# The weights, the output projection, the first norm and the gated layer in one block

**Profile.** The page is one execution under the profiler, slowest core; times in us unless marked ns, Lnnn a source line. Parts: engine busy times, 40 slices in busy tenths (PEclk is TensorE's granted clock), DMA queues, the critical chain, the costliest instruction groups (busy, mean ns, idle before and its releaser), DMA issues. The chain is left out here.

```text
span 3654.5 us, 67295 instructions
## 1 busy us (share of the span) xinstructions
PE 3093.8 (85%) x22820; PEld 1725.1 (47%) x22821; DVE 2528.3 (69%) x6769; ACT 1738.5 (48%) x2072; POOL 1445.1 (40%) x745
## 2 busy tenths in 40 slices
PE   3619999999999999999953378887999996999997
PEld 1301333333333333333313244444666665999995
DVE  5739999999999999999516767773555554333334
ACT  2300788888888888888861112221222222211112
POOL 2320677877777878777850000000001102111110
PEclk8855999999999999999986689998999997999998
DMA  2852333333443333333013100003000003555555
GB/s 77 225 148 55 83 86 86 87 87 86 87 86 85 84 85 81 84 84 84 31 27 62 34 18 18 11 0 108 13 13 18 20 13 119 186 177 184 179 181 184
DMA packets 197622, 308.68 MB, mean 84 GB/s; under 512 B 86224, under 2 KB 142384, under 8 KB 195184
## 3 DMA queue, kind: packets, MB, share of 16 engines
q1 hardware_dynamic: 188576, 282.09, 29.6%
q0 software_dynamic: 7632, 22.16, 1.7%
q10 hardware_dynamic: 1152, 1.05, 0.1%
HBM read 238.91 MB, written 62.13 MB: 82 GB/s over the span
## 5 line engine op out<-in xcount | busy, mean ns | idle before, releaser
L702 DVE CUSTOM_DVE_ANT_0 ps_r<-ps_r,toep 128x512 f32<-128x512 f32 x2048 | 1353.0, 717 | 129.3 <-PE ps_r L635 89.2
L791 ACT ACTIVATE prob<-ps_s,csc 128x1024 f32<-128x1024 f32 x768 | 831.1, 1120 | 142.3 <-PE ps_s L657 120.6
L635 PE MATMUL ps_r<-p 96*128 96x512 bf16 x2048 | 740.5, 400 | 89.0 <-DMA p<-scr_scratch 74.8
L749 POOL TENSOR_TENSOR tb<-tb,toep 128x1024 f32<-128x1024 f32 x256 | 606.6, 2369 | 407.6 <-ACT tb L781 369.4
L657 PE MATMUL ps_s<-p 120*128 120x512 bf16 (+1 forms) x2048 | 610.7, 380 | 32.7 <-ACT tb L781 25.7
L752 POOL TENSOR_TENSOR tb<-tb,mb 128x1024 f32<-128x1024 f32 x256 | 605.7, 2366 | 20.1
L673 PE MATMUL ps_o<-prob,vp 128*32 128x256 f32 x8192 | 548.2, 385 | 1.9 <-ACT prob L788 1.5
L635 PEld LDWEIGHTS ps_r<-p 96*128 96x128 bf16 x2048 | 197.6, 97 | 562.6 <-DVE mp L702 341.5
L781 ACT ACTIVATE tb<-ps_s 128x1024 f32<-128x1024 f32 x256 | 263.7, 1030 | 174.7 <-PE ps_s L657 173.3
L673 PEld LDWEIGHTS ps_o<-prob,vp 128*32 128x32 f32 x8192 | 213.6, 109 | 270.2 <-issue 177.8
L657 PEld LDWEIGHTS ps_s<-p 120*128 120x128 bf16 (+1 forms) x2048 | 189.3, 98 | 244.6 <-ACT tb L781 63.8
(11 more groups left out here) (304 smaller groups left out, 3263.0 us busy)
## 6 DMA issues: line engine op xcount, KB each, us to landing
moe_w<-in_W_dram SPq DMA_DIRECT2D x79, 1024.0 KB, 11.8
p<-scr_scratch SPq DMA_DIRECT2D x288, 192.0 KB
mb<-mrow_scratch SPq DMA_DIRECT2D x16, 2048.0 KB, 8.3
scr_scratch<-part SPq DMA_DIRECT2D x64, 384.0 KB, 6.0
p<-scr_scratch SPq DMA_DIRECT2D x96, 128.0 KB
moe_pt<-slots_scratch SPq DMA_DIRECT2D x72, 132.0 KB, 2.1
vscr_scratch<-vsb SPq DMA_DIRECT2D x2, 4096.0 KB, 15.9
vp<-vscr_scratch SPq DMA_DIRECT2D x16, 512.0 KB, 22.9
```

Of the source, the lines that this page charges most:

```text
L635: pe.matmul(ps_r[:, bank, :], buf[:, hh, 0, qt * P:(qt + 1) * P], buf[:, hh, 1, kc * CH:(kc + 1) * CH], start=True, stop=True)\
L702: dve.tensor_tensor_reduce(ps_r[:, bank, :], ps_r[:, bank, :], toep[:, col:col + CH], 1.0, -3.0e38, ALU.mult, ALU.max, mp[:, whose.par, hh ...
L749: pool.tensor_tensor(tb[:, k % DIAGS], tb[:, k % DIAGS], toep[:, col:col + CH].unsqueeze(1) .broadcast_to([P, 2, CH]), ALU.mult).then_inc( ...
L791: act.activation(prob[:, n % RING], ps_s[:, mine % 2], ACT.Exp, scale=csc[:, qb * TB + kb:qb * TB + kb + 1]).then_inc(s["exp"], 1)
```

**Timings so far.**

| what | us |
|---|---|
| median of three runs (3662.7 to 3696.2) | 3683.9 |
| profiled execution: time, span | 3656.2, 3654.5 |
| last DVE operation of the attention ends (start 1888.96, 0.29 long) | 1889.3 |
| first DVE operation on the weights starts | 1904.1 |
| last normalization of the gated layer ends (start 2468.39, 1.38 long) | 2469.8 |
| the nine quantizing operations on a chunk, 128x1024: sum of their means | 8.3 |
| the nine on a tile's hidden rows, 128x704: sum of their means | 6.1 |
| residual sum, statistics, aggregate and normalization of a tile on DVE | 0.42, 0.41, 0.16, 0.41 |

**Computes.**

```python
x = _layernorm(x + out @ Wo.T + bo)

def fp4_quant_dequant(x):              # the last dim in blocks of 16
    scale = jnp.maximum(jnp.max(jnp.abs(xb), axis=-1, keepdims=True) / 6.0, 1e-12)
    idx = jnp.searchsorted(_MID, jnp.abs(xb / scale))
    return (_GRID[idx] * jnp.sign(xb / scale) * scale).reshape(shape)

def fp4_linear(x, w):
    return jnp.einsum('bsk,nk->bsn', fp4_quant_dequant(x), fp4_quant_dequant(w))

h = _silu(fp4_linear(x, w_gate)) * fp4_linear(x, w_up)
x = _layernorm(x + fp4_linear(h, w_down))
...
```

**Patch.** The three blocks become one, `stage_dense`, written out for all tiles, so that its waits compare with constants. The projection of tile i + 8 and one third of the quantizing of the next chunk's rows are put into step i of the gated layer. PE adds both residuals to its sums by a product with the identity. POOL adds the bias to the input. ACT copies the sums out of PSUM and normalizes (`Identity` with a scale and a bias per row), where DVE did it before; DVE keeps the statistics and makes the scale and the bias from the roots. ACT, not DVE, copies the turned weights. ps_u has one buffer instead of two, and the bank of the turned hidden rows two instead of one. The quantizing, unchanged in its nine operations, is cut into steps that can be interleaved.

```diff
-def quantize(dve, done, base, x, out, scale, inv, v, m):
-    ...
+QSTEPS = ((0, 3), (3, 6), (6, 9), (9, 9))
+
+def quantize_step(dve, done, base, k, x, out, scale, inv, v, m):
+    if k:
+        dve.wait_ge(done, up_to(base + k))
+    if k == 0:
+        dve.tensor_reduce(scale, blocks(x), AX.X, ALU.max, apply_absolute_value=True).then_inc(done, 1)
+    ...
-def stage_ffn_weights(nc, g, a):
-    ...
-def normalize(dve, s, k, x, out, st, mv, rstd):
-    ...
-def stage_attention_out(nc, g, a):
-    ...
-def stage_ffn(nc, g, a):
-    ...
+def stage_dense(nc, g, a):
+    ...
+        ps_u = ctx.enter_context(nc.psum_tensor("ps_du", [P, 3 * CH], F32))
+        ps_t = ctx.enter_context(nc.psum_tensor("ps_dt", [P, 2, CH], F32))
+        ps_d = ctx.enter_context(nc.psum_tensor("ps_dd", [P, CH], F32))
+        ps_y = ctx.enter_context(nc.psum_tensor("ps_dy", [P, CH], F32))
+        ps_a = ctx.enter_context(nc.psum_tensor("ps_da", [P, CH], F32))
+        cuts = [(0, CH), (CH, 2 * CH), (2 * CH, 2 * F)]
+        ...
+                for which, n in enumerate(("w_gate", "w_up")):
+                    sp.dma_start(wn[which * P // 2:(which + 1) * P // 2, :],
+                                 a[n].rearrange("(p r) k -> p (r k)", r=WROWS)).then_inc(sw["load"], 16)
+                sp.dma_start(bo[:], a["bo"].partition_broadcast(P)).then_inc(s["w"], 16)
+                load(0)
+                sp.dma_start(wo[:], a["WoT"].rearrange("(c p) n -> p c n", p=P)).then_inc(s["w"], 16)
+                sp.wait_ge(sw["load"], up_to(32))
+                sp.dma_start(wd[:].rearrange("p (c f) -> p c f", c=KC),
+                             a["w_down"].rearrange("(c p) f -> p c f", p=P)).then_inc(sw["load"], 16)
+                load(1)
+                for c in range(2, CHUNKS):
+                    sp.wait_ge(s["y"], up_to((c - 1) * TPC))
+                    load(c)
+            ...
+                    pool.tensor_tensor(x[:, c % 2], x[:, c % 2], bo[:].unsqueeze(1).broadcast_to([P, TPC, D]), ALU.add)\
+                        .then_inc(s["xb"], 1)
+            ...
+                def out_rows(k, turned):
+                    c, t = divmod(k, TPC)
+                    pe.wait_ge(s["zc"], up_to(k))
+                    pe.wait_ge(s["xsev"], up_to(2 * turned))
+                    pe.wait_ge(s["xb"], up_to(c + 1))
+                    pe.matmul(ps_y[:, 0:D], ident[:], x[:, c % 2, t, :], start=True, stop=False)
+                    pe.wait_ge(s["aev"], up_to(k + 1))
+                    for kc in range(KC):
+                        mm = pe.matmul(ps_y[:, 0:D], aT[:, k % 2, kc, :], wo[:, kc, :], start=False, stop=(kc == KC - 1))
+                    mm.then_inc(s["y"], 1)
+
+                def turn_rows(c, done):
+                    pe.wait_ge(s["qa"], up_to(QS * (c + 1)))
+                    for kc in range(KC):
+                        if kc == 0:
+                            pe.wait_ge(s["aev"], up_to(done))
+                        else:
+                            pe.wait_ge(s["zc"], up_to(done))
+                        for t in range(TPC):
+                            mm = pe.transpose((ps_y if kc else ps_a)[:, t * P:(t + 1) * P],
+                                              xq[:, t * D + kc * P:t * D + (kc + 1) * P], ident[:])
+                        mm.then_inc(s["qtr"], 1)
+
+                def up(i):
+                    c, t = divmod(i, TPC)
+                    pe.wait_ge(s["h"], up_to(i))
+                    pe.wait_ge(s["xsev"], up_to(2 * (c + 1)))
+                    for kc in range(KC):
+                        for lo, hi in cuts:
+                            mm = pe.matmul(ps_u[:, lo:hi], xs[:, c % 2, kc, t * P:(t + 1) * P], wgu[:, kc, lo:hi],
+                                           start=(kc == 0), stop=(kc == KC - 1), skip_group_check=True)
+                    mm.then_inc(s["up"], 1)
+
+                ...
+                def down(i):
+                    pe.wait_ge(s["zd"], up_to(i))
+                    pe.matmul(ps_d[:, 0:D], ident[:], x1[:, i, :], start=True, stop=False)
+                    for f in range(FT):
+                        if f % (FT // 2) == 0:
+                            pe.wait_ge(s["trev"], up_to(2 * i + f // (FT // 2) + 1))
+                        mm = pe.matmul(ps_d[:, 0:D], hT[0:rows_of(f), i % 2, f, :], wdn[0:rows_of(f), f, :],
+                                       start=False, stop=(f == FT - 1))
+                    mm.then_inc(s["down"], 1)
+
+                ...
+                for i in range(NT):
+                    c, t = divmod(i, TPC)
+                    turned = min(CHUNKS, c + 1 + (t == TPC - 1))
+                    if t == TPC - 1 and c + 1 < CHUNKS:
+                        turn_rows(c + 1, min(NT, i + FAR))
+                    if i + FAR < NT:
+                        turn_heads(i + FAR, turned)
+                    if t < TPC - 1 and i + 1 < NT:
+                        up(i + 1)
+                    if i:
+                        turn_hidden(i - 1)
+                    if i + FAR < NT:
+                        out_rows(i + FAR, turned)
+                    if t == TPC - 1 and i + 1 < NT:
+                        up(i + 1)
+                    if i:
+                        down(i - 1)
+                turn_hidden(NT - 1)
+                down(NT - 1)
+            ...
+                def norm_z(c):
+                    act.wait_ge(s["zneg"], up_to(2 * c + 2))
+                    for t in range(TPC):
+                        act.activation(x1[:, c * TPC + t, :], z[:, c % 2, t, :], ACT.Identity, bias=nz[:, t:t + 1],
+                                       scale=rz[:, t:t + 1]).then_inc(s["znorm"], 1)
+
+                ...
+                for i in range(NT):
+                    c, t = divmod(i, TPC)
+                    if t == 0:
+                        if c + 1 < CHUNKS:
+                            root_z(c + 1)
+                        if c >= 2:
+                            root_d(c - 2)
+                        if c + 1 < CHUNKS:
+                            norm_z(c + 1)
+                    if t == TPC - 1 and c + 1 < CHUNKS:
+                        rows(c + 1)
+                    if i + FAR < NT:
+                        heads(i + FAR)
+                    if t < TPC - 1 and i + 1 < NT:
+                        silu(i + 1)
+                    if i:
+                        hidden(i - 1)
+                    if i + FAR < NT:
+                        kept(i + FAR)
+                    if t == TPC - 1 and i + 1 < NT:
+                        silu(i + 1)
+                    if t == 0 and c >= 2:
+                        norm_d(c - 2)
+                    if i:
+                        summed(i - 1)
+            ...
+                for k in range(3):
+                    weigh(k, 0)
+                for k in range(TPC):
+                    stats_z(k)
+                gather_z(0)
+                for k in range(3, 6):
+                    weigh(k, 0)
+                invert_z(0)
+                for k in range(6, QS):
+                    weigh(k, 0)
+                for k in range(QS):
+                    quantize_rows(0, k)
+                for k in range(QS):
+                    weigh(k, 1)
+                for k in range(TPC, 2 * TPC):
+                    stats_z(k)
+                for i in range(NT):
+                    c, t = divmod(i, TPC)
+                    dve.wait_ge(s["silu"], up_to(i + 1))
+                    dve.wait_ge(s["q"], up_to(QS * i))
+                    dve.tensor_tensor(h[:], sg[:, i % 2], ps_u[:, F:2 * F], ALU.mult).then_inc(s["h"], 1)
+                    if i >= 2:
+                        stats_d(i - 2)
+                    if i and i - 1 + FAR < NT:
+                        stats_z(i - 1 + FAR)
+                    if t == 0 and c + 1 < CHUNKS:
+                        gather_z(c + 1)
+                    if t == 0 and c >= 2:
+                        gather_d(c - 2)
+                    dve.wait_ge(s["h"], up_to(i + 1))
+                    for k in range(QS):
+                        quantize_hidden(i, k)
+                        if k == 4 and t == 0:
+                            if c + 1 < CHUNKS:
+                                invert_z(c + 1)
+                            if c >= 2:
+                                invert_d(c - 2)
+                    if c + 1 < CHUNKS:
+                        for k in range(*QSTEPS[t]):
+                            quantize_rows(c + 1, k)
+                stats_d(NT - 2)
+                stats_d(NT - 1)
+                for c in range(CHUNKS - 2, CHUNKS):
+                    gather_d(c)
+                    invert_d(c)
```

More of the change, by code:

```diff
@@ new lines, in quantize_step @@
+    if k == 0:
+        dve.tensor_reduce(scale, blocks(x), AX.X, ALU.max, apply_absolute_value=True).then_inc(done, 1)
+    elif k == 1:
+        dve.tensor_scalar(scale, scale, 1.0 / 6.0, 1e-12, ALU.mult, ALU.max).then_inc(done, 1)
+    elif k == 2:
+        dve.reciprocal(inv, scale).then_inc(done, 1)
+    elif k == 3:
```

(174 more changed lines are left out.)

417 lines of the change are left out of this document (86 added, 331 removed).

**Outcome.** Faster: a run takes 3.8% less time than it did.

The kernel took 3539.4 us (median of four runs, 3536.4 to 3543.7) against 3680.2 us before: a ratio of 0.962, with a 95% interval of 0.957 to 0.967. Over all of its runs the kernel before lies in two groups, 3650 to 3663 and 3676 to 3701 us, and its profiled execution (3656.2 us) belongs to the lower one, 24 us under the median, so the two profiled executions differ by only 3654.5 - 3537.7 = 117 us of span. The traces divide these 117.

A forecast was written before the change was run, and what follows sets the result against it. PE was taken to set the step: 12.4 us each, 397 us, plus 85 ahead and 8 behind, gave 490 against 580, 90 us saved. Predicted 3595 us, between 3555 and 3640 in 8 of 10 cases.

The forecast's parts named there:

- the projection's own stretch ends: Output projection: folded with first norm and rows' quantizing into the gated layer's 32 steps, ending its separate 142 us.
- the steps grow: Gated layer: PE's work per tile goes from 8.9 to 11.3 us; a step, 10.5 us before, takes 12.4.
- part of the weights' 78 us: Loading and quantizing of weights ahead of the projection: part of its 78 us comes to lie over the first chunk.
- 12.4 us for each of 32 steps: Interleaved gated steps: PE's 11.3 us plus waits, 12.4 us a step, 397 us in all.
- 11.3 us of PE's work: Each step: PE's 8.9 us per tile plus residual product, three projection products and four transposes, together about 2.4.
- waits of some 3 us per chunk: Steps: ACT waits for roots at a chunk's first tile, PE for transposed rows at its last, some 3 us per chunk.
- the forecast's 490 us: Replaced blocks: 397 us of steps, 85 ahead and 8 behind, 490 against 580 us before.
- The 85 us ahead of the first h: Ahead of the gated steps: 85 us until the first gated product h.
- PE sets the step: Interleaved steps: PE's 11.3 us exceeds DVE's 9.9 busy, 10.5 with gaps, so PE bounds each step.
- 90 us: Replaced blocks: the saving forecast, 490 against 580 us.
- the way to lose: New ring: PE waits so often its clock falls to 0.65, a step takes over 16 us, kernel 3720; slower by over 1% 0.04.
- a saving on DVE: Each step: residual sum and normalization leave DVE (0.8 us); rows' quantizing (2.1) and second norm's statistics (0.6) come in.

**Why the forecast had the direction right and the size too small.**

**The main cause.** The output projection no longer stands ahead of the gated layer as a stretch in which PE and DVE wait for each other. Until the first gated product it was 235.6 us before and 78.6 us after, and the steps grew by only 30 us, from 344.9 to 374.7. Kernels between the two divide this into four parts. In this order they are, by medians, with the change of the replaced blocks in the traces in brackets: 43 us (25.6) from constants and an order of PE and ACT that lets the projection of the next chunk run during the quantizing of this one (3637.1 us, of which the order alone is 23 against the same kernel with constants); 46 us (49.5) from the single block in two passes (3591.3 us); 36 us (29.2) from the residual sums on PE and the norms on ACT (3555.8 us); and 16 us (22.9) from laying the projection into the gated steps (3539.4 us). The first median is larger than its stretch because the median of before lies 24 us above its profile, which no trace explains. The second part is a bundle of which 16 us lie ahead of the first h and 33 in the steps; what in it gave how much was not measured. The sizes hold for this order: given back to DVE in the interleaved steps, the same sums and norms cost 29 us (38 in the blocks).

**Right: the projection's own stretch ends, the steps grow.** The forecast said that 142 us of projection and part of the weights' 78 us would leave the path, and that each step would carry more. It read the projection as badly filled: PE worked 15.9 of 50 us there at a granted clock of 0.65. After the change PE was busy 43.0 of a chunk's 47.0 us at 1.00. This agrees with the Trainium skill, "Perfetto Trace Analysis", Optimization Strategy, which says that where the most-contended engine changes over time, interleaving the regimes may help, in addition to optimizing within each. Here the second half of that sentence weighed more: with both passes kept apart but each well ordered the kernel took 3555.8 us, and the interleaving itself gave the last 16 (22.9 in the blocks).

**Wrong: PE's work in the step, and how often it was paid.** The forecast took 12.4 us for each of 32 steps: 11.3 us of PE's work and 1.1 us of waits. (It named waits of some 3 us per chunk, 0.75 per step; the other 0.35 has no term of its own.) From the first h to the last the 31 intervals took 352.3 us where that makes 31 x 12.4 = 384.4. PE worked 318.8 us of them, against 31 x 11.3 = 350.3, and waited 33.5, against 34.1. So the waits came out as taken, and the 32 us are PE's work. Two things are in it. The work per tile was read where the clock was not full. These are two chunks of the gated layer before, four tiles each (stretch, its length, busy us and instructions of PE, PEld, DVE, ACT and POOL, granted clock, DMA share, GB/s):

```profile
2248.82:2289.68 40.86, 34.33 (x120) 19.93 (x120) 32.73 (x57) 9.57 (x20) 2.03 (x2) 1.00 0.04 13
...
2330.62:2373.97 43.35, 36.82 (x120) 21.57 (x120) 32.73 (x57) 9.58 (x20) 2.03 (x2) 0.92 0.03 12
```

At a granted clock of 1.00 PE worked 34.33 us, 8.6 per tile, at 0.92 it worked 36.82; the forecast took 8.9. At 1.00, where the new steps stood, a full chunk has 42.99 us of work, 10.7 per step, so what came in is (42.99 - 34.33) / 4 = 2.2 us per step and not 2.4. And the sum charged all of it to all 32 steps, although eight of the 32 tiles are projected before the first step: PE worked 37.4 us in the first chunk of steps, 38.7 in the one that had no projection left, and 27.7 in the last three steps, against 45.2 and 33.9 in the sum. These 32 us are most of the 37 by which the forecast's 490 us exceeded the measured 453.3. The 85 us ahead of the first h came out as 78.6, 6 us less, and what it had behind the last h, one step and 8 us, 20.4 together, as 22.4.

**Wrong: "PE sets the step".** With the two norms moved back to DVE and PE's instructions left as they were, a chunk in the middle of the steps grew from 47.0 to 52.5 us and the replaced blocks from 453.3 to 478.7; two runs of that kernel took 3561 us and two 3593. Of the 5.5 us, 3.7 were PE's same instructions at a granted clock of 0.90 instead of 1.00. With the sums moved too, which took work off PE, the chunk still grew to 54.7 us and the blocks to 491.5. In the changed kernel itself the chunk that had no projection left had 4.3 us less work for PE than a full one, and was only 1.5 us shorter (45.5 against 47.0). DVE was busy 83% of a full chunk, and 80% and 85% of the two longer ones, so DVE did not set it alone either. What the runs show in its place is a ring of waits, in which PE, ACT and DVE each wait for what another has to finish; work added to DVE came back in it almost whole: 25 us more in the blocks for 26 us of norms. Where the steps hold the gated layer alone, PE does set the pace: 9.2 us, with PE busy 97%; there sums and norms on DVE changed a chunk only from 36.8 to 38.0 us, while PE's work in it fell from 36.2 to 34.5.

**Missed: the base.** The forecast subtracted 90 us, read in a profile, from the median. The profiled execution of before took 3656.2 us, 24 us less than the median of the runs; of the 141 us only 117 can be seen between the two profiles, 127 in the replaced blocks and 10 given back outside them. So the 51 us by which 141 exceeds 90 are 37 in the blocks and 24 of the base, less these 10. A second profile of the kernel before, at 3651.1 us, was as short, so where the 24 us lie was not found.

**Not seen: the way to lose.** The forecast's risk was that PE would wait so often that its granted clock would fall to 0.65. In the middle of the steps it was 1.00. The risk was real in kind: with the norms back on DVE in the steps the granted clock of a chunk was 0.90, and in a separate first pass in which PE waited 12.0 us for every chunk's quantizing it was 0.71, at 25.2 us per chunk.

**A part that the forecast priced only as a saving on DVE.** The square roots of a chunk's norm switch ACT's table of functions. The Trainium skill, "ScalarE: Activation LUTs", What ACT_TABLE_LOAD costs, gives 1283 ns for one load; the groups of both profiles show 1283. Before, in the gated layer, the silu at each chunk's end came behind such a switch and DVE waited for the root and normalized in line: the h that followed came 12.3 us after the one ahead of it, where 9.5 was the usual step. In the new block, split into two passes and with all sums and norms still on DVE, the second norm comes two chunks later, and a chunk took 38.0 us where it had taken 42.4 on average (2163.2 to 2417.9 us, six chunks). The steps away from the norm were 9.5 to 9.6 us before and 9.3 to 9.5 there, so nearly all of the 4.4 us lies in the two steps around it. Some of it is the clock: the chunks of before took 40.9 us at a granted clock of 1.00 and 43.2 to 43.9 at 0.92, and those of the two passes stood at 1.00. How much of these 4.4 us is the later norm, and how much the second bank for the turned rows, was not separated.

**What to carry to other kernels.**

Before two stages are interleaved, see whether each overlaps its own engines: a changed order of PE and ACT alone gave 23 us, and two well-ordered passes came within 16 us of the interleaved kernel. Ask of each stretch what moving work off an engine is worth there: sums and norms off DVE gained 4.6 us per chunk where DVE was full, 1.2 where PE was, and 7.7 in the middle of interleaved steps where neither was full. Price an engine's work at the granted clock that the new stretch will have. And when work is moved from a stage into a loop, count for each iteration what it carries; the first and the last ones carry less.

**What the runs showed of the hardware that was not expected.**

DVE operations with two inputs in SBUF took longer when POOL's addition ran at the same time. In the kernel whose separate first pass let PE wait for every chunk's quantizing, POOL added the bias to the input while DVE quantized (timeline):

```profile
2043.55 2.44 POOL L920 TENSOR_TENSOR d_x<-d_x,d_bo 128x1024 f32<-128x1024 f32 x1 [23.37 <-DMA d_x<-in_x_dram]
2043.82 3.24 DVE L838 TENSOR_TENSOR d_ma<-d_va,d_ma 128x1024 f32<-128x1024 f32 x1
```

The DVE operation took 3.24 us, where the same one takes 1.22 with POOL idle. In the changed kernel a DVE operation on 128x4 elements took 2.10 us instead of 0.16 (at 1933.14 us). POOL was adding the bias then too (from 1932.46 us). So the bias that was moved to POOL, eight operations of 2.3 to 2.8 us each, can cost DVE up to 2 us each time the two fall together. In the full steps it cost nothing that shows: a chunk with it took 47.1 us (2156.50 to 2203.58) and the next one, without it, 47.0.

The granted clock differed with how the engines were ordered, for the same work of PE: over the projection in a pass of its own PE worked 46% of the time at 0.71 when it took turns with DVE (10.93 of 24 us), and 72% at 0.88 to 1.00 when it did not (20.22 of 28 us).
